# Expert layer rebuilt: gathered blocks of 128 token slots with expert weights fetched by index

## The diff under test

The expert stage no longer computes every expert for every token. The routing chain also gives each (token, choice) a slot: slots are grouped by expert, each expert padded to a multiple of 256, at most 94 blocks of 128 slots (47 pairs, each pair of one expert). During the attention the normalised tokens are stored to DRAM in bf16 (`xn_d`), the expert weights are copied to DRAM in bf16 (`wexp_d`, 12 KB for each of 128 rows of an expert), and 64 indirect DMAs scatter the token numbers into `slot_d`. In the expert stage each block gathers its 128 token rows (2 KB each), transposes them on TensorE, computes gate and up, Silu and product, transposes, computes down and stores the rows to `rows_d`. The weights of a pair are gathered into one of two `ring` buffers (1.5 MB); where the expert is that of the pair two back, all indices are out of bounds and nothing is fetched. Between the blocks run the 64 rounds of the shared expert. At the end, for each 128 tokens, 32 shared down matmuls and 8 matmuls of diagonal combine weights with the four gathered rows of each token are summed. The attention result waits in DRAM (`yp_d`) meanwhile.

```diff
...
+    w["wexp"] = np.ascontiguousarray(np.concatenate([gu, dn], axis=2).reshape(E * 128 * 3, 2048))
...
+    hid = bv_(32, 16 * T).rearrange("p (k t) -> p k t", k=16)
+    ring = [bv_(96 + 12 * i, 6144) for i in range(2)]
...
+    xg = [bv_(132 + 2 * i, C) for i in range(3)]
...
+    rowsb = [bv_(160.5 + 2 * i, C) for i in range(2)]
...
+    rg = [bv_(96 + 8 * i, 4 * C) for i in range(3)]
...
+        e.wait_ge(sl_st, 16 * 64)
+        e.dma_start(out=xidx[:, 0:NTL], in_=slot_d.ap().rearrange("(n p) o -> p (n o)", p=128),
+                    allow_slow_non_contiguous=True).then_inc(sl_z, 16)
+        for qb in range(4):
+            e.wait_ge(d_ya, 29 + qb)
+            for t in range(4 * qb, 4 * qb + 4):
+                e.dma_start(out=yp_r[t], in_=yacc[:, t, :]).then_inc(yp_st[qb], 16)
...
+        for n in range(NTL):
+            e.wait_ge(d_rb, n + 1)
+            e.dma_start(out=rows_r[n], in_=rowsb[n % 2]).then_inc(rw_st[n % 2], 16)
...
+        def copy_w(x, s):
+            e.wait_ge(a_ex, s)
+            e.dma_start(out=wexpd_r[x], in_=wexp_r[x]).then_inc(wc_cp, 16)
...
+            if hp == NP - 1:
+                e.wait_ge(d_idx, 1)
             e.dma_start(out=wkp[hp % 2], in_=wk1_r[hp]).then_inc(wk_ld[hp % 2], 16)
             e.dma_start(out=wqp[hp % 2], in_=wq1_r[hp]).then_inc(wq_ld[hp % 2], 16)
+            if hp < 6:
+                for i in range(3):
+                    copy_w(3 * (hp - 1) + i, 64 * (hp - 1) + 8 + 18 * i)
+            elif hp == 6:
+                copy_w(15, 64 * 5 + 8)
+                e.wait_ge(sl_z, 16)
+                e.wait_ge(d_slot, 1)
+                for t in range(NT):
+                    for k in range(4):
+                        e.indirect_dma_start(out=slot_d.ap(), out_offset=bass.IndirectOffsetOnAxis(ap=slot_k[:, k * 16 + t:k * 16 + t + 1], axis=0),
+                                             in_=tokid[:, t:t + 1], in_offset=None).then_inc(sl_st, 16)
...
+        def xgather(n):
+            if n >= 3:
+                e.wait_ge(p_tx, n - 2)
+            e.indirect_dma_start(out=xg[n % 3], out_offset=None, in_=xn_d.ap(),
+                                 in_offset=bass.IndirectOffsetOnAxis(ap=xidx[:, n:n + 1], axis=0)).then_inc(xg_ld[n % 3], 16)
+
+        def wgather(m):
+            if m >= 2:
+                e.wait_ge(p_dr, 2 * m - 2)
+            e.indirect_dma_start(out=ring[m % 2], out_offset=None, in_=wexp_d.ap(),
+                                 in_offset=bass.IndirectOffsetOnAxis(ap=widx[:, m:m + 1], axis=0),
+                                 bounds_check=last_row, oob_is_err=False).then_inc(ring_ld[m % 2], 16)
...
+        wgather(0)
+        xgather(0)
+        xgather(1)
+        wgather(1)
+        for n in range(2, NTL):
+            xgather(n)
+            if n % 2 and n // 2 + 1 < NW:
+                wgather(n // 2 + 1)
...
+        for t in range(NT):
+            if t >= 3:
+                e.wait_ge(p_y, t - 2)
+            for k in range(4):
+                e.indirect_dma_start(out=rg[t % 3][:, k * C:(k + 1) * C], out_offset=None, in_=rows_d.ap(),
+                                     in_offset=bass.IndirectOffsetOnAxis(ap=slot_k[:, k * 16 + t:k * 16 + t + 1], axis=0)).then_inc(rg_ld[t % 3], 16)
...
+            if s == RSTEP:
+                e.wait_ge(d_mb, 1)
+                e.wait_ge(d_kq, 8 * hp + 8 + 2 * ((s % 64) // 16) + 1)
+                e.matmul(bank(6)[:, 0:256], tri3[:, 0:128], mskb, start=True, stop=True)
+                e.matmul(bank(6)[:, 256:512], tri3[:, 128:256], mskb, start=True, stop=True).then_inc(p_rk, 1)
+            if s == RSTEP + 3:
+                e.wait_ge(d_rv, 1)
...
+        def tr(n):
+            e.wait_ge(xg_ld[n % 3], 16 * (n // 3 + 1))
+            if n >= 2:
+                e.wait_ge(a_tx, n - 1)
+            for ci in range(8):
+                m = e.transpose(bankb(3 + n % 2)[:, ci * 128:(ci + 1) * 128], xg[n % 3][:, ci * 128:(ci + 1) * 128], ident_bf[:])
+            m.then_inc(p_tx, 1)
+
+        def gu(n):
+            e.wait_ge(a_tx, n + 1)
+            if n:
+                e.wait_ge(d_hr, n)
+            if n % 2 == 0:
+                e.wait_ge(ring_ld[n // 2 % 2], 16 * (n // 4 + 1))
+            for ci in range(8):
+                m = e.matmul(bank(5), xgT[n % 2][:, ci * 128:(ci + 1) * 128], ring[n // 2 % 2][:, ci * 512:(ci + 1) * 512],
+                             start=(ci == 0), stop=(ci == 7))
+            m.then_inc(p_gr, 1)
+
+        def htr(n):
+            e.wait_ge(d_hr, n + 1)
+            if n:
+                e.wait_ge(d_ht, n)
+            for ci in range(2):
+                m = e.transpose(bankb(2)[:, ci * 128:(ci + 1) * 128], hr[n % 2][:, ci * 128:(ci + 1) * 128], ident_bf[:])
+            m.then_inc(p_ht, 1)
+
+        def dn(n):
+            e.wait_ge(d_ht, n + 1)
+            if n:
+                e.wait_ge(d_rb, n)
+            for hf in range(2):
+                for ci in range(2):
+                    m = e.matmul(bank(6 + hf), hrT[n % 2][:, ci * 128:(ci + 1) * 128], ring[n // 2 % 2][:, 4096 + ci * 1024 + hf * 512:4096 + ci * 1024 + (hf + 1) * 512],
+                                 start=(ci == 0), stop=(ci == 1))
+            m.then_inc(p_dr, 1)
+
+        def sh(i):
+            k, tb = i // 4, i % 4
+            D = k // 2
+            if i % 8 == 0:
+                e.wait_ge(g_ld[D % 2], 16 * (D // 2 + 1))
+                e.wait_ge(u_ld[D % 2], 16 * (D // 2 + 1))
+            if i:
+                e.wait_ge(d_h, i)
+            for which, w, done in ((0, wg[D % 2], p_ga), (1, wu[D % 2], p_up)):
+                for ci in range(8):
+                    m = e.matmul(bank(which), w[:, ci, (k % 2) * 128:(k % 2 + 1) * 128],
+                                 xnT[:, ci, tb * 512:(tb + 1) * 512], start=(ci == 0), stop=(ci == 7))
+                m.then_inc(done, 1)
...
+        NS = 4
+        for i in range(NS):
+            sh(i)
+        tr(0)
+        done = NS
+        for n in range(NTL):
+            gu(n)
+            if n + 1 < NTL:
+                tr(n + 1)
+            if n:
+                dn(n - 1)
+            if done < 64 and done - NS < (n + 1) * (64 - NS) / NTL:
+                sh(done)
+                done += 1
+            htr(n)
+        dn(NTL - 1)
+        while done < 64:
+            sh(done)
+            done += 1
+        for t in range(NT):
+            if t == 0:
+                e.wait_ge(wd_ld, 16 * 16)
+                e.wait_ge(d_h, 64)
+                e.wait_ge(d_rb, NTL)
+            if t >= 4:
+                e.wait_ge(d_y, t - 3)
+            b = 2 * (t % 4)
+            for hf in range(2):
+                for k in range(16):
+                    m = e.matmul(bank(b + hf), hid[:, k, t * 128:(t + 1) * 128], wds[k][:, hf * 512:(hf + 1) * 512],
+                                 start=(k == 0), stop=False)
+            e.wait_ge(rg_ld[t % 3], 64 * (t // 3 + 1))
+            e.wait_ge(d_dg, 4 * t + 4)
+            for hf in range(2):
+                for k in range(4):
+                    m = e.matmul(bank(b + hf), dg[t % 2][:, k * 128:(k + 1) * 128],
+                                 rg[t % 3][:, k * C + hf * 512:k * C + (hf + 1) * 512], start=False, stop=(k == 3))
+            m.then_inc(p_y, 1)
...
+            yield e.tensor_single_scalar(new_n, e_n, 16.0, ALU.is_lt)
+            yield tt(psel[:, 0:46], e_n[:, 2:48], e_n[:, 0:46], ALU.is_gt)
+            yield tt(new_n[:, 2:48], new_n[:, 2:48], psel[:, 0:46], ALU.mult)
+            yield e.tensor_scalar(e_n, e_n, 128.0, p_far, ALU.mult, ALU.add)
+            yield e.scalar_tensor_tensor(widx, new_n, -FAR, e_n, ALU.mult, ALU.add)
...
```

More of the change, by code:

```diff
@@ L24 @@
 KCAP = 1536.0
+NTL = 94
+NW = 47
+FAR = 1000000.0
 def prep_weights(inp):
@@ L55, in prep_weights @@
     w["corr_bias"] = np.ascontiguousarray(g("L1_ffn_correction_bias"))
-    for n in ("gate_w", "up_w", "down_w"):
-        w[n] = np.ascontiguousarray(g("L1_ffn_" + n))
+    gate, up, down = (g("L1_ffn_" + n) for n in ("gate_w", "up_w", "down_w"))
+    gu = np.concatenate([gate.reshape(E, 8, 128, EH), up.reshape(E, 8, 128, EH)], axis=3)
+    gu = gu.transpose(0, 2, 1, 3).reshape(E, 128, 8 * 512)
+    dn = down.reshape(E, 2, 128, C).transpose(0, 2, 1, 3).reshape(E, 128, 2 * C)
+    w["wexp"] = np.ascontiguousarray(np.concatenate([gu, dn], axis=2).reshape(E * 128 * 3, 2048))
+    tab = np.zeros((128, 144), dtype=np.float32)
+    tab[:, 0:48] = np.arange(48)
+    tab[:, 80:96] = 256.0 * np.arange(16)
+    tab[:, 128] = np.arange(128) + FAR
+    w["ctab"] = tab
+    w["ctok"] = np.ascontiguousarray((np.arange(16)[None, :] * 128 + np.arange(128)[:, None]).astype(np.int32))
+    w["zslot"] = np.zeros((NTL, 128), dtype=np.int32)
     w["sgwT"] = np.ascontiguousarray(g("L1_ffn_shared_gate_w").T)
@@ L203, in build_program @@
     selp = spl
[L204 to L211, removed]
+    xidx = fv(198, NTL).bitcast(I32)
+    widx = fv(202, 48).bitcast(I32)
+    psel = sm[:, 0:256]; ws = sm[:, 256:272]; kord = fv(201, 256)
```

(236 more changed lines are left out.)

116 lines of the change are left out of this document (58 added, 58 removed).

## What the kernel has to compute

```python
# layer 1, per core: S = 2048 tokens, C = 1024, E = 16 experts of width 256, K = 4 per token, HS = 2048
xn = layernorm(x)
x = x + attention(xn) + ffn(xn)

def ffn(xf):
    sg = xf @ shared_gate_w.T;  su = xf @ shared_up_w.T
    shared_out = (silu(sg) * su) @ shared_down_w.T
    topk_idx, w, _ = route(xf, router_w, correction_bias)      # 4 experts of 16 for each token
    combine = zeros((S, E)).at[arange(S)[:, None], topk_idx].add(w)
    g = einsum('sc,ech->esh', xf, gate_w)
    u = einsum('sc,ech->esh', xf, up_w)
    hw = silu(g) * u * combine.T[:, :, None]
    return shared_out + einsum('esh,ehc->sc', hw, down_w)
```

## Where the time went without the edit

| what | value |
|---|---|
| time, median of 3 (lowest, highest) | 2258.53 us (2253.74, 2263.1) |
| profiled execution | 2253.94 us, span 2252.4 us |
| cores, span | 2241.8 to 2252.4 us |
| mean granted TensorE clock | 0.985 to 0.988 |
| busy, PE / DVE / ACT / POOL | 91% / 50% / 36% / 8% |
| DMA, mean over the span | 57 GB/s |
| chain that ended last | PE 72%, ACT 9%, DVE 8% |

### Its profile

How to read it: one execution, slowest core, us unless ns; L and a number is a source line. 1 busy time by engine, 2 the same in 40 slices (tenths; PEclk the granted TensorE clock), 3 DMA queues, 4 the chain that set the end, 5 groups by cost and what they waited for, 6 DMA issues and landing times.

```text
span 2252.4 us, 31802 instructions; the slowest of 8 cores (2241.8 to 2252.4 us)
## 1 busy us (share of the span) xinstructions
PE 2044.2 (91%) x10762; PEld 888.7 (39%) x10762; DVE 1125.3 (50%) x1949; ACT 818.5 (36%) x990; POOL 186.9 (8%) x230
## 2 busy tenths in 40 slices
PE   0579958988989999999998999999999999999999
PEld 0234425544422332233222344444444444444444
DVE  3555156655358877777777323223334334334333
ACT  1115424443158888888888310110110110110110
POOL 1000033432000000000000100000000000000000
PEclk9999979999999999999999999999999999999999
DMA  8202511242171021101103642242242242242203
GB/s 177 72 24 38 89 49 67 76 104 57 47 204 47 1 47 46 25 22 47 37 1 38 95 56 29 29 57 28 38 75 38 38 75 38 38 75 38 38 10 150
DMA packets 99354, 127.31 MB, mean 57 GB/s; under 512 B 22144, under 2 KB 71680, under 8 KB 99072
## 3 DMA queue, kind: packets, MB, share of 16 engines
q0 software_dynamic: 79888, 54.80, 18.4%
q1 hardware_dynamic: 19312, 70.48, 9.2%
HBM read 163.08 MB, written 16.98 MB: 80 GB/s over the span
## 4 chain that ended last, share of the span: by engine, by line
PE 72%; ACT 9%; DVE 8%; issue 5%; DMA 4%; POOL 1%; SPq 1%; DVEq 0%; ACTq 0%; POOLq 0%
PE ps L810 30%; PE ps L825 15%; ACT arena L983 9%; PE ps L747 6%; PE ps L497 4%; PE ps L736 3%; PE ps L722 3%; DMA arena<-x 3%; PE ps L474 3%; PE ps L648 2%; PE ps L610 2%; DVE arena L1277 2%; PE ps L598 1%; DMA arena<-x_d 1%; DVE arena L1306 1%
## 5 line engine op out<-in xcount | busy, mean ns | idle before, releaser
L810 PE MATMUL ps<-arena 128*128 128x512 bf16 x3072 | 665.6, 380 | 0.0
L983 ACT ACTIVATE arena<-ps 128x1024 bf16<-128x1024 f32 x512 | 511.0, 1025 | 100.1 <-PE ps L736 84.1
L810 PEld LDWEIGHTS ps<-arena 128*128 128x128 bf16 x3072 | 300.9, 98 | 363.5 <-issue 2.2
L893 ACT ACTIVATE arena<-ps 128x512 bf16<-128x512 f32 x192 | 114.6, 597 | 820.6 <-PE ps L810 820.6
L1306 DVE TENSOR_TENSOR arena<-arena 128x1024 bf16<-128x1024 bf16 x512 | 346.1, 688 | 130.7 <-ACT arena L983 128.6
L747 PE MATMUL ps<-arena 128*65 128x512 bf16 x1024 | 319.8, 394 | 43.2 <-DVE arena L1277 33.9
L825 PE MATMUL ps<-arena 128*128 128x512 bf16 x1536 | 332.5, 379 | 0.0
L1337 DVE TENSOR_TENSOR arena<-arena,ps 128x512 bf16<-128x512 bf16 x128 | 88.1, 688 | 288.3 <-PE ps L810 288.3
L1350 DVE TENSOR_TENSOR arena<-arena,ps 128x512 f32<-128x512 f32 x192 | 132.1, 688 | 196.9 <-PE ps L825 196.9
L825 PEld LDWEIGHTS ps<-arena 128*128 128x128 bf16 x1536 | 150.3, 98 | 181.2
L736 PE MATMUL ps<-arena 64*128 64x512 bf16 x1024 | 201.5, 390 | 10.9 <-DVE arena L1269 9.0
(11 more groups left out here) (143 smaller groups left out, 1457.3 us busy)
## 6 DMA issues: line engine op xcount, KB each, us to landing
arena<-x SPq DMA_DIRECT2D x32, 512.0 KB, 4.1
arena<-erel_d SPq DMA_DIRECT2D x16, 992.0 KB, 9.5
x_d<-arena SPq DMA_DIRECT2D x16, 512.0 KB, 2.8
arena<-x_d SPq DMA_DIRECT2D x16, 512.0 KB, 15.7
arena<-cmb_d SPq DMA_DIRECT2D x16, 512.0 KB, 8.8
arena<-gate_w POOLq DMA_DIRECT2D x16, 512.0 KB, 11.1
arena<-up_w POOLq DMA_DIRECT2D x16, 512.0 KB, 12.8
arena<-down_w POOLq DMA_DIRECT2D x16, 512.0 KB, 14.4
```

The lines of the kernel that those rows point to most:

```text
L810: m = e.matmul(bank(2 * (i % 3) + which), w[:, ci, (k % 2) * 128:(k % 2 + 1) * 128], xnT[:, ci, tb * 512:(tb + 1) * 512], start=(ci == 0), ...
L893: e.activation(sg[i % 4], bank(2 * (i % 3)), AF.Silu).then_inc(a_si, 1)
L983: e.activation(attn[s % 4], ps[:, (s % 2) * 1024:(s % 2) * 1024 + 1024], AF.Exp).then_inc(a_ex, 1)
```

## Expected

The prediction took TensorE to bound the expert stage: 2258.5 us, less 343 of PE work, plus 175 for fetches, 15 for the combination, 10 for the start and 15 for an attention stall, gave about 2130 us, between 2000 and 2235.

## Timing with the edit

Slower: a run takes 6.2% more time than it did.

The changed kernel takes 2403.57 us (median of 4) against 2260.82 us for the kernel before beside it: a ratio of 1.0616, 95% interval 1.0571 to 1.0661. Slower, where 2130 us was forecast. Medians in this document can hold slow executions, in which the cores of one die ran at a lower clock, and every ratio, taken against executions of the kernel before beside it, leaves them out.

The account below looks back on a forecast made before the run.

Parts of the forecast that it names:

- The work removed: Expert stage: 4608 matmuls become 2792, or 605 us, plus about 50 us of transposes; PE needs 343 us less.
- some 5 to 6 us are lost on each of 32 fetches: about 175 us: Expert stage: token gather queues behind each new expert's weight fetch of 9 to 10 us; TensorE has 4 us of work meanwhile.
- the sum: Whole kernel: 2258.5 - 343 + 175 + 15 + 10 + 15 = about 2130 us.
- 10 for the start: Expert stage: 10 us added for its start.
- gave pairs without one 11 us: Expert stage: a pair of blocks takes about 11 us of PE, shared rounds included.
- 64 scatters ... I put 15 us on a stall of the attention there: Ahead of the expert stage: scatters at about 1 us each precede the last projection weights on one queue; 15 us.
- The longer routing chain fits between the attention steps: Ahead of the expert stage: the longer routing chain fits between attention steps, with no time added.
- the 15 us set aside for its transfers: Combination: about 2 MB moves in the 8.7 us of PE per 128 tokens; 15 us added.
- The rival: Row gathers at half the densest stretch's rate: over 450 us in all, about 2300 us; chance of slower 0.07.

## Looking back

### Why the prediction was wrong

**The work removed.** It counted 2792 matmuls and about 50 us of transposes in place of 4608 matmuls. That held: the 640 matmuls of the combination took 152 us, and the expert loop (all blocks and the shared rounds between them), with its order changed, kept TensorE busy for 552 us at a clock of 0.95, against about 517 us reckoned at the full one.

**The main cause: the order on the GpSimd queue.** For each pair of blocks the weight gather waits for its buffer, and the token gather of the same pair stands behind that wait and behind the fetch. TensorE then waited for tokens 45 times, 249 us in all, 5.5 us each, and the loop took 880 us. With only the token gathers moved ahead of the weight gather, the loop took 651 us and the kernel went from 1.0616 to 0.9646 of the time before. The prediction named this wait and its size (5 to 6 us), and the fetch itself ran at about the assumed speed: 1.57 MB in 4.8 to 6.7 us, where 6 us were assumed. What failed is the step "some 5 to 6 us are lost on each of 32 fetches: about 175 us", which was the whole price of the waiting. The loop came out at 702 us in the sum (517 of matmuls, 175 for the fetches, 10 for the start) and took 880: 91 us more of busy TensorE, 74 more of waiting for tokens, and 13 more of other idle time.
- *The waits.* It put the wait down to the fetch and gave pairs without one 11 us. They took 15.6 us, and waited 41 us together. With all but the first two fetches removed a pair still took 14.2 us, and TensorE still waited 112 us for tokens: the gather was late because it was issued late, and the fetch ahead of it made it later. In 27 of the 30 pairs that fetch, the wait was 5.8 us on average, as forecast. The other three lost 51 us; there loads of the shared expert's weights stood ahead of a token gather on the same queue, which was not in the sum.
- *The clock.* The sum took every matmul at 0.217 us. With idle gaps of some 6 us in nearly every pair, the granted clock of the loop averaged 0.84, the engine switching between 2.4 and 1.2 GHz, and eight transposes measured 1.01 us after a gap against 0.61 us without one. The changed order alone took TensorE's busy time from 608 to 552 us.

  The Trainium skill, "TensorE: Matmul & The Clock Gate", section "What's actually happening", says that the throttled state is the default and that activity releases it. The trace agrees: 0.84 with the gaps, 0.95 without most of them.

The Trainium skill, "DMA: Bandwidth & Descriptors", section "SWDGE vs HWDGE vs iDMA", states that only one queue is allocated to the DMAs that GpSimd issues. Its section "Two DMAs through the same engine are not ordered" adds that within one queue of one DMA engine descriptors start in order, though they are pipelined. The trace agrees in what it shows: token gathers issued 1.3 us after a weight gather reached TensorE 9.1 us (median) after the weight gather's issue where it fetched, and 5.7 us where it fetched nothing.

**The scatters.** The prediction allowed 15 us, for the last projection weights standing behind 64 scatters on one queue. With the scatters alone removed (and made-up token numbers in their place) the kernel took 2302.49 us, 101 us less. The wait that was named is real on four of the eight cores, and larger than the 15 us: TensorE stood 31 to 48 us for those weights. The fastest core of the changed kernel shows it so:

```profile
PE ps L833 <- DMA arena<-Wk: 40.3, 1, 40.3
```

With 64 gathers of 4-byte pieces in place of the scatters, these four cores still waited 23 to 26 us: the place in the queue alone costs that. The scatters' own packets added to it, as the last of them moved some 23 us after its issue on the fastest core.

On the other four cores, the slowest among them, another effect comes first, and it was not in the sum: while scatters are issued every 1.27 us, the attention's steps themselves stretch. On the slowest core four in a row took 14.1 to 16.5 us and the next 25.6, where one takes 1.2 us otherwise, and 33 steps were done where 111 are usual. So the failed step is "64 scatters ... I put 15 us on a stall of the attention there": it priced only their place in the queue, and that too low.

**The start.** "The longer routing chain fits between the attention steps" held: 108 steps in the 130 us from 930, where 109 were done before. But the load of the residual stream during the first attention steps ended later, and the expert stage began about 20 us late even without scatters. VectorE waited for that load, in the kernel before and in the changed one (total us, times, longest):

```profile
DVE arena L1292 <- DMA arena<-x_d: 4.9, 1, 4.9
...
DVE arena L1543 <- DMA arena<-x_d: 27.3, 1, 27.3
```

The first two copies of expert weights to DRAM (1.5 MB each) are issued at the same time, at 651.9 and 672.6 us, and the pieces of the load pause twice, between landings at 655.3 and 667.9 us and at 676.8 and 688.7 us. That fits the copies as the cause; a kernel without them was not run.

**The combination.** 139 us of matmuls (640 x 0.217) took 152 us at 223 GB/s: the 15 us set aside for its transfers were right.

**The rival.** The slower outcome named ahead, gathers at half the rate, is not what happened: the rate held, and the moment of issue did not. Its own sum doesn't come out either: 450 us in place of the 175 makes 2258.5 - 343 + 450 + 40, which is about 2405 us, not 2300. That 2405 lies beside the measured time is chance, since the slow gathers behind it were not there.

The sum again: 2130 forecast; plus about 177 us in the expert stage (855 expected, 1032 taken), plus about 105 us ahead of it (15 expected, 120 taken), is about 2412 us. The 10 us over the span of 2402 are where the sum started: a median of 2258.5 us against a span of 2252.4, and 998 us of matmuls in a stage of 1002. Both errors together turned a gain of 6% into a loss of 6%. With both causes taken away, token gathers first and no scatters, the kernel took 2087.08 us, 7.5% less than the kernel before. That is a measure of time only: without the scatters its token numbers are made up.

**Open.** Why scatters stretch the steps of engines that do not touch them. Their packets fill almost nothing (about 32 small ones every 1.27 us, 2% of the DMA engines' time on the slowest core). In the stretched steps of the slowest core the trace records the semaphore update of a score matmul 5.0 to 14.6 us after the matmul's end, and once 23.7 us, where 0.02 us is the median, and ScalarE's exponential starts only then. Without scatters no update is late on any core. The copy of the last expert's weights, which stands just ahead of the scatters on the queue, is not the reason: its last packet ended at 1086 us, and the longest steps come after that. Spreading the scatters to one every 2.3 us gave back 46 of 101 us, although it made the projection weights late by itself (6 to 19 us). Gathers of the same 4-byte pieces cost 54 us in their place. So the writing doesn't explain it alone, the rate matters, and cores differ: four of eight showed no late update under the gathers. It was not tried whether fewer, larger scatters avoid it, nor whether a third weight buffer would remove the 78 us that TensorE waits for weights in the changed order.

### What to carry to other kernels

On an in-order queue a transfer is as late as every wait ahead of it. Put first what needs no wait, and ask of each transfer when it can be issued, not only how long it lasts; here the order of two calls was worth some 220 us of the kernel's time. When a change trades a dense engine for one that waits, price its remaining work at the clock that the gaps leave, and do not treat small indirect DMAs as free for the other engines because their queue and bytes look empty.

### What the runs showed of the hardware that was not expected

- 64 scatters of 128 4-byte elements, issued in 82 us, cost the kernel 92 to 101 us; the same number of 4-byte gathers cost 54 to 57 us. While the scatters ran, semaphore updates of TensorE on the slowest core came up to 14.6 us late (23.7 us once).
- An indirect gather whose indices are all out of bounds still takes 1.01 us of GpSimd, like one that fetches 1.57 MB.
- Fetches of 12 KB rows by index ran at 235 to 328 GB/s on the slowest core while all eight cores ran the same stage; the densest stretch of the kernel before had shown 253 GB/s.
